# Layer 2 of a four-layer network on Trainium2: one set of transposes for logits and experts, bf16 counts, expert biases moved to the sparse stage

### Which function is being tuned?

```python
h_s = _experts_mlp(u, g_shared, W1_s, b1_s, W2_s, b2_s).sum(axis=-2)   # 2 shared experts, H = 512
scores = jax.nn.sigmoid(u @ centroids)                                 # 8 routed experts
gpk, i_topk = jax.lax.top_k(scores, K)                                 # K = 2
gk = gpk / scores.sum(axis=-1, keepdims=True)
routed_all = _experts_mlp(u, g_routed, W1_r, b1_r, W2_r, b2_r)
routed_topk = jnp.take_along_axis(routed_all, i_topk[..., None], axis=2)
h_r = (gk[..., None] * routed_topk).sum(axis=-2)
return u + h_s + h_r
# _experts_mlp: gelu(rmsnorm(x) * g @ W1 + b1) @ W2 + b2
```

### Which lines change?

The logits are computed from the transposed scaled rows, which the shared experts need as well, so the transposes and the copy of the rows that are only normalized go; the scale is divided out again in four tanh calls, one per tile, whose scale is the reciprocal (`inverse`, with a half in the router weights). The one-hots and counts are bf16, as are the two constant matrices that they are multiplied with. The routed experts' second biases are no longer multiplied with the turned gates (which go too), but added by VectorE to each tile's output in the sparse stage, from a copy of all eight in every partition. The shared bias is split in three bf16 parts and added by one product of 512 columns. The statistics of the rows are computed one turn earlier, which adds a turn ahead of the first. Buffers and loads follow; those lines are left out here.

```diff
-        ln_dve = Steps(sem("ln_dve"), [f"{x}{k}" for x in ("stats", "mean", "xn", "xr") for k in range(G)])
+        ln_dve = Steps(sem("ln_dve"), [f"{x}{k}" for x in ("stats", "mean") for k in range(G)])
+        xn_dve = Steps(sem("xn_dve"), [f"xn{k}" for k in range(G)])
+        xr_dve = Steps(sem("xr_dve"), [f"xr{k}" for k in range(G)] + ["inverse"])
         ln_pool = Steps(sem("ln_pool"), "var rstd sq mean2 meps r2")
-        xT_act = Steps(sem("xT_act"), "xnT xrT")
+        xT_act = Steps(sem("xT_act"), "xrT")
...
+            sp.dma_start(w.b2_all.rearrange("p e n -> p (e n)"),
+                         expert_bias.rearrange("(a e) n -> a (e n)", a=1).broadcast_to([P, K * P])).then_inc(b2_in, 16)
+            sp.wait_ge(b2_in, 16)
...
             def biases(b, u):
-                pe.wait_ge(gT_act.sem, gT_act.at(b, "gT"))
-                for k in range(G):
-                    mm = pe.matmul(m.F[u][:, P * k:P * k + P], w.gT[u][:, P * k:P * k + P], w.b2x[:, :],
-                                   start=False, stop=True, skip_group_check=True)
-                mm.then_inc(out_pe.sem, 1)
+                pe.wait_ge(const_dve.sem, const_dve.at(0, "low"))
+                pe.matmul(m.F[u][:, :].rearrange("p (k c) -> p k c", k=G), w.ones_b,
+                          w.b2_parts.unsqueeze(1).broadcast_to([P, G, P]),
+                          start=False, stop=True, skip_group_check=True).then_inc(out_pe.sem, 1)
 
             def count(t, b, u):
                 pe.wait_ge(R.sem, R.at(b, "onehots"))
                 if exists(b - 1):
                     pe.wait_ge(place_dve.sem, place_dve.at(b - 1, "counts"))
-                pe.matmul(m.O[:, 0:K * G], m.upto[:, :], w.ohs[:, :, :].rearrange("p k e -> p (k e)"),
+                pe.matmul(m.O[:, 0:K * G], w.upto_b, w.ohs[:, :, :].rearrange("p k e -> p (k e)"),
                           start=True, stop=False, skip_group_check=True)
-                pe.matmul(m.O[:, 0:K * G], m.ones[:, :], w.counts[:, :, :].rearrange("p k e -> p (k e)"),
+                pe.matmul(m.O[:, 0:K * G], w.ones_b, w.counts[:, :, :].rearrange("p k e -> p (k e)"),
                           start=False, stop=False, skip_group_check=True)
                 for j in range(1, G):
-                    mm = pe.matmul(m.O[:, K * j:K * G], m.ones[:, :],
+                    mm = pe.matmul(m.O[:, K * j:K * G], w.ones_b,
                                    w.ohs[:, 0:G - j, :].rearrange("p k e -> p (k e)"),
                                    start=False, stop=(j == G - 1), skip_group_check=True)
                 mm.then_inc(count_pe.sem, 1)
-
-            def gates_turned(t, b, u):
-                pe.wait_ge(R.sem, R.at(b, "weight"))
-                free = M.freed(t, "gT")
-                if free:
-                    pe.wait_ge(*free)
-                for k in range(G):
-                    mm = pe.transpose(m.M[0:K, P * k:P * k + P], w.weight[u][:, k, :], m.ident[:, :])
-                mm.then_inc(M.ready, 1)
...
                     if nxt is not None:
-                        if i == 3:
-                            pe.wait_ge(ln_dve.sem, ln_dve.at(nxt, f"xn{G - 1}"))
-                            free = M.freed(t, "xnT")
+                        if i == 4:
+                            pe.wait_ge(xr_dve.sem, xr_dve.at(nxt, f"xr{G - 1}"))
+                            free = M.freed(t, "xrT")
                             if free:
                                 pe.wait_ge(*free)
                             for k in range(G):
-                                mm = pe.transpose(m.M[:, P * k:P * k + P], w.xn[q][:, k, :], m.ident[:, :])
+                                mm = pe.transpose(m.M[:, P * k:P * k + P], w.xr[q][:, k, :], m.ident[:, :])
                             mm.then_inc(M.ready, 1)
                         if i == 5:
-                            pe.wait_ge(xT_act.sem, xT_act.at(nxt, "xnT"))
+                            pe.wait_ge(xT_act.sem, xT_act.at(nxt, "xrT"))
+                            pe.wait_ge(const_dve.sem, const_dve.at(0, "low"))
                             free = M.freed(t, "logit")
                             if free:
                                 pe.wait_ge(*free)
                             for k in range(G):
-                                mm = pe.matmul(m.M[:, K * k:K * k + K], w.xnT[:, P * k:P * k + P], w.router[:, :],
+                                mm = pe.matmul(m.M[:, K * k:K * k + K], w.xrT[q][:, P * k:P * k + P], w.router[:, :],
                                                start=True, stop=True)
                             mm.then_inc(M.ready, 1)
-                        if i == 6:
-                            pe.wait_ge(ln_dve.sem, ln_dve.at(nxt, f"xr{G - 1}"))
-                            if cur is not None:
-                                pe.wait_ge(place_dve.sem, place_dve.at(cur, "place"))
-                            for k in range(G):
-                                mm = pe.transpose(m.O[:, P * k:P * k + P], w.xr[q][:, k, :], m.ident[:, :])
-                            mm.then_inc(xrT_pe.sem, 1)
                 if cur is not None:
                     biases(cur, u)
-            turns(pe, body, count=PAIRS, start=-1)
+            turns(pe, body, count=PAIRS)
...
-                        if i == 1:
-                            act.wait_ge(M.ready, M.filled(t, "gT"))
-                            act.wait_ge(rows_dve.sem, rows_dve.at(0, "ones1"))
-                            if exists(cur - 2):
-                                act.wait_ge(out_pe.sem, out_pe.at(cur - 2, "base"))
-                            act.activation(w.gT[u][0:K, :], m.M[0:K, :], ACT.Copy).then_inc(gT_act.sem, 1)
                     if nxt is not None:
-                        if i == 3:
-                            act.wait_ge(M.ready, M.filled(t, "xnT"))
-                            act.activation(w.xnT, m.M[:, :], ACT.Copy).then_inc(xT_act.sem, 1)
+                        if i == 4:
+                            act.wait_ge(M.ready, M.filled(t, "xrT"))
+                            if exists(nxt - 2):
+                                act.wait_ge(in_pe.sem, in_pe.at(nxt - 2, f"c{CH - 1}"))
+                            act.activation(w.xrT[q], m.M[:, :], ACT.Copy).then_inc(xT_act.sem, 1)
                         if i == 5:
+                            act.wait_ge(xr_dve.sem, xr_dve.at(nxt, "inverse"))
                             act.wait_ge(M.ready, M.filled(t, "logit"))
                             if exists(nxt - 1):
                                 act.wait_ge(R.sem, R.at(nxt - 1, "weight"))
-                            act.activation(w.g_v0[:, :, :], m.M[:, 0:G * K].rearrange("p (k e) -> p k e", k=G),
-                                           ACT.Tanh, scale=0.5).then_inc(logit_act.sem, 1)
-                        if i == 6:
-                            act.wait_ge(xrT_pe.sem, xrT_pe.at(nxt, "xrT"))
-                            if exists(nxt - 2):
-                                act.wait_ge(in_pe.sem, in_pe.at(nxt - 2, f"c{CH - 1}"))
-                            act.activation(w.xrT[q], m.O[:, :], ACT.Copy).then_inc(xT_act.sem, 1)
-            turns(act, body, count=PAIRS, start=-1)
+                            for k in range(G):
+                                a = act.activation(w.g_v0[:, k, :], m.M[:, K * k:K * k + K], ACT.Tanh,
+                                                   scale=w.inverse[:, k:k + 1])
+                            a.then_inc(logit_act.sem, 1)
+            turns(act, body, count=PAIRS)
...
+            def constants():
+
+                C = const_dve
                 dve.memset(w.counts[:, :, :].rearrange("p k e -> p (k e)"), 0.0)
-                for gT in w.gT:
-                    dve.memset(gT, 0.0).then_inc(rows_dve.sem, 1)
-                dve.tensor_tensor(w.b2x[32:33, :], w.b2s[32:33, 0, :], w.b2s[32:33, 1, :], ALU.add)
-                dve.wait_ge(rows_dve.sem, rows_dve.at(0, "clear1"))
-                for gT in w.gT:
-                    dve.memset(gT[32:33, :], 1.0).then_inc(rows_dve.sem, 1)
+                dve.memset(w.ones_b, 1.0)
+                dve.tensor_copy(w.upto_b, m.upto[:, :])
+                dve.tensor_scalar(w.router[:, :], w.router[:, :], 0.5, None, ALU.mult)
+                dve.tensor_tensor(w.b2x[:, :], w.b2s[:, 0, :], w.b2s[:, 1, :], ALU.add).then_inc(C.sem, 1)
+                dve.wait_ge(C.sem, C.at(0, "sum"))
+                dve.tensor_copy(w.b2_parts, w.b2x[:, :]).then_inc(C.sem, 1)
+                dve.wait_ge(C.sem, C.at(0, "high"))
+                dve.tensor_tensor(w.b2x[:, :], w.b2x[:, :], w.b2_parts, ALU.subtract).then_inc(C.sem, 1)
+                dve.wait_ge(C.sem, C.at(0, "rest"))
+                dve.tensor_copy(w.b2_parts[32:33, :], w.b2x[32:33, :])
+                dve.tensor_copy(w.b2_parts[64:65, :], w.b2x[64:65, :]).then_inc(C.sem, 1)
+                dve.wait_ge(C.sem, C.at(0, "middle"))
```

(134 more changed lines are left out.)

3 lines of the change are left out of this document (removed).

### Where does the old version spend its time?

How to read it: one execution, slowest core, us unless ns; L and a number is a source line. 1 busy time by engine, 2 the same in 40 slices (tenths; PEclk the granted TensorE clock), 3 DMA queues, 4 the chain that set the end, 5 groups by cost and what they waited for, 6 DMA issues and landing times. The chain is left out here.

```text
span 1956.9 us, 42808 instructions
## 1 busy us (share of the span) xinstructions
PE 1591.2 (81%) x12584; PEld 1115.3 (57%) x12585; DVE 1146.8 (59%) x3797; ACT 897.2 (46%) x2117; POOL 580.8 (30%) x830
## 2 busy tenths in 40 slices
PE   0788888885999959998997598788874958888887
PEld 0555555552344436776996366565553745666665
DVE  3667777753565525443443577877772237778784
ACT  0456666661344433333553365555541314555554
POOL 0011111101344335652222243544443012333331
PEclk9899999996999988998998698988896978999999
DMA  6423222217960000001222533333311423444542
GB/s 223 98 60 72 65 65 65 65 34 210 290 209 1 1 1 23 28 27 45 62 62 77 140 90 89 90 85 85 85 30 40 127 57 87 104 90 89 108 87 50
DMA packets 213918, 162.06 MB, mean 83 GB/s; under 512 B 21981, under 2 KB 196927, under 8 KB 213414
## 3 DMA queue, kind: packets, MB, share of 16 engines
q1 hardware_dynamic: 197360, 134.01, 26.7%
q0 software_dynamic: 10496, 19.31, 4.0%
q10 hardware_dynamic: 5942, 7.24, 1.1%
HBM read 69.11 MB, written 92.80 MB: 83 GB/s over the span
## 5 line engine op out<-in xcount | busy, mean ns | idle before, releaser
L472 ACT ACTIVATE prob<-T 128x384 f32<-128x384 f32 (+1 forms) x768 | 363.8, 525 | 125.8 <-PE T L291 89.7
L250 PE MATMUL S<-tri,ident_b 128*128 128x256 bf16 x512 | 150.3, 294 | 104.2 <-DMA stack<-parts_dram 60.4
L574 DVE TENSOR_REDUCE rowmax<-S 128x1 f32<-128x128 f32 x512 | 144.6, 282 | 127.9 <-PE S L269 125.0
L575 DVE TENSOR_REDUCE rowmax<-S 128x1 f32<-128x256 f32 x512 | 211.3, 413 | 0.0
L577 DVE TENSOR_REDUCE rowmax<-S 128x2 f32<-128x512 f32 x256 | 164.4, 684 | 54.9 <-PE S L273 54.9
L313 PE MATMUL O<-prob,vaug 128*32 128x256 f32 (+1 forms) x3072 | 188.5, 365 | 1.4 <-ACT prob L472 1.4
L694 POOL TENSOR_TENSOR X<-X,gated 128x256 f32<-128x256 f32 (+1 forms) x48 | 35.2, 734 | 430.9 <-DVE gated L635 429.7
L269 PE MATMUL S<-stack 65*128 65x256 bf16 x512 | 149.1, 291 | 0.0
L250 PE MATMUL T<-tri,ident_b 128*128 128x256 bf16 x512 | 147.0, 287 | 1.6 <-DMA stack<-shift 1.0
L289 PE MATMUL T<-stack 128*128 128x256 bf16 x512 | 146.0, 285 | 0.0
L460 ACT ACTIVATE oTn<-O 128x256 f32<-128x256 f32 x192 | 73.5, 383 | 148.1 <-PE O L313 146.3
(11 more groups left out here) (404 smaller groups left out, 3967.9 us busy)
## 6 DMA issues: line engine op xcount, KB each, us to landing
stack<-parts_dram SPq DMA_DIRECT2D x192, 192.0 KB, 4.1
parts_dram<-parts SPq DMA_DIRECT2D x96, 192.0 KB, 2.3
sparse_x<-zeros SPq DMA_DIRECT2D x1, 16896.0 KB, 61.8
sparse_y<-zeros SPq DMA_DIRECT2D x1, 16896.0 KB, 121.9
parts_dram<-parts SPq DMA_DIRECT2D x96, 128.0 KB, 1.9
parts_dram<-parts SPq DMA_DIRECT2D x96, 64.0 KB, 1.6
prob<-sparse_x SPq DMA_DIRECT2D x72, 64.0 KB, 1.8
sparse_y<-prob POOLq DMA_DIRECT2D x72, 64.0 KB, 1.8
```

What stands on the lines that cost most here:

```text
L250: pe.matmul(bank[:, 0:384].rearrange("p (a c) -> p a c", a=3)[:, 0:3:2, :], m.ident_b[:, :], m.tri2[:, tri, :, :], start=True, stop=False, ...
L472: act.activation(m.prob[:, h % PRING, 0:W], m.T[h % 2][:, 0:W], ACT.Exp, scale=scale)\
L574: dve.tensor_reduce(m.rowmax[:, 0, h:h + 1], S[:, 0:128], AX.X, ALU.max)
L575: r = dve.tensor_reduce(m.rowmax[:, 1, h:h + 1], S[:, 128:384], AX.X, ALU.max)
```

### What were the times without the change?

| | |
|---|---|
| median of 3 runs | 1957.41 us |
| the profiled execution's own time | 1959.36 us |
| its span, granted TensorE clock | 1956.9 us, 0.917 |
| TensorE busy | 1591.2 us, 81% |
| VectorE busy | 1146.8 us, 59% |
| ScalarE busy | 897.2 us, 46% |
| GpSimd busy | 580.8 us, 30% |
| first to last matmul of the shared experts' outputs (L763) | 750.3 to 892.7 us |
| the 72 output copies of the sparse stage (L1189) | 909.5 to 1059.0 us |

### What happened to the run time?

Run time went down by 0.52%.

The changed kernel takes 1952.82 us (median of 13 runs), the one before 1958.96 us (13 runs, the three that gave 1957.41 us among them). The ratio is 0.9948, 95% interval 0.9928 to 0.9967: 10.2 us less by the ratio (6 to 14 us), 6.1 us less by the two medians, where 16 us were predicted. The point of the prediction was 1941 us, and the measured time lies 0.2 us inside the upper end of its range.

A forecast was written before the change was run, and what follows sets the result against it. The prediction took TensorE, without a gap, to bound the routing stage: 22 us saved over eight turns, less 4 at the start and 1.5 at the end, some 16 us less, giving 1941 us, range 1932 to 1953 us.

The forecast's parts named there:

- TensorE bounds the routing stage, and every product taken from it is time: Layer 2 routing stage: TensorE busy 37.40 of 37.40 us, so work it drops is time unless another engine becomes late.
- 2.8 us less per turn of four tiles: Routing stage: the savings on TensorE's products together, 2.8 us per turn, 22 us over eight turns.
- the four terms: Savings per routing turn: counts 0.9 us, turned gates 0.7, one set of four transposes 0.45, bias products 0.7.
- A start 4 us longer: Start of routing: second statistics, constants and four tanh instead of one stand ahead of the first counts, estimated 4 us.
- an end 1 to 2 us longer: End of routing: the last group's eight scatters on GpSimd no longer hide behind the shorter turn, 1 to 2 us.
- the sum: Routing savings less the longer start and end: 22 - 4 - 1.5, some 16 us less.
- No stall in the middle of the turn: Routing turn: scaled rows needed about 6.8 us in, VectorE's work ahead about 6.2; a small stall was called possible.
- The added bias and the second register load fit into VectorE's waits in the sparse stage: Sparse stage: both fit into VectorE's waits, with no time charged in the sum.
- The strongest way to the other side: Sparse stage: register load ahead of the output copy does not fit, 72 turns each 0.4 us longer, 29 us, 1970 us.

### Why was the prediction right about the routing stage and wrong about the sparse one?

**TensorE bounds the routing stage, and every product taken from it is time: right.** The forecast was 2.8 us less per turn of four tiles. Measured: 18.62 us per turn before, 15.77 after, 2.85 less, and 2.41 less in the last turn (a mean of 2.79). The 18.7 us that the prediction gave for a turn was half of a window of 37.40 us, which is a little more than two turns (37.24); nothing hung on it. TensorE is busy 31.16 of 31.16 us in a window of about two turns of the changed kernel. Of the four terms two can be read singly: the counts 0.53 us for 1.43, the bias product 0.38 for 1.16. The other two, no turned gates and one set of transposes, are what is left: 1.17 us, where 1.15 had been forecast.

**A start 4 us longer: right; an end 1 to 2 us longer: it did not come.** The first counts come 3.6 us later, but at the first bias product 1.5 us are left, since the first turn is shorter too. That saving had been counted among the eight turns already, so start and first turn together agree with the sum (2.8 saved against 4 lost is +1.2, measured +1.5). At the end the way from the last bias product to the first sparse output is 16.7 us for 16.6. The last of the eight scatters that were to stick out ends 1.1 us ahead of the last bias product (874.03 plus 0.97, and 876.16): they still hide. There the prediction had charged 1.5 us for nothing.

**No stall in the middle of the turn: right.** The scaled rows of the next group were said to be ready about 0.6 us ahead of their transposes. In a turn read from the trace they were ready 1.2 us ahead (at 804.70, with the transposes at 805.93). Six of the seven turns of the changed kernel have the same 15.77 us, the last, which prepares no group, 14.44, and the window has no gap of TensorE.

**The added bias and the second register load fit into VectorE's waits in the sparse stage: the step that failed.** It put both at nothing, without a row of that stage. VectorE's output step, which takes a tile's result to the buffer that is stored, was a copy and is now an add. From the first to the last, the 72 output steps span 157.2 us in place of 149.5, and these 7.7 us are the main cause that the gain is 10 us and not 18 (from the start of the routing stage to the last sparse output it is 325.8 us before, 315.7 after, and 307.7 with the output step put back to a plain copy). They come from what VectorE does for the output step and from nothing else: with that step put back to a plain copy and the routed experts' second biases left out, the rest of the change kept, the span is 149.5 us again. The second register load by itself is not it: with the load kept and a plain copy behind it, 149.9 us. Nor is the add longer than the copy: both 292 ns. What costs is above all the work between the end of the wait for the products and the add: an empty instruction that carries a wait, and 64 ns of register work for the address of the bias. They make the output step start 1.39 to 1.55 us after its products' start in place of 1.20 to 1.30, some 0.2 us later in each of the four turns of the loop.

**How far the 7.7 us can be divided up.** With the empty instruction alone added to the kernel before, the span rose from 149.5 to 151.8 us: 2.3 us. With the wait for the products moved behind the empty instruction, the same instructions otherwise, it fell from 157.2 to 154.4: 2.8 us. The other 2.6 us stand between the empty instruction alone and the same with an add of a fixed bias and no second load (154.4), though the output step is equally late in both (1.30 us). The difference is seen in the one turn of four that has the loop's branch, where the way from the output step to the weight copy is 1.26 us in the one and 1.47 in the other (1.36 in the changed kernel); why, stays open. Nor is the load quite free in the changed kernel: in one turn of four its check ends 0.07 us after the last of the output products, by their modelled ends, and there the add is 0.25 us later than the copy was, in the others 0.17 to 0.20. There the stream goes on 0.12 us after these ends in place of 0.04, which is an estimated 1.4 us at most in 18 such turns, and no run takes the load alone out of the changed kernel.

**How 0.2 us off the critical path came onto it.** VectorE's stream runs in order: output step, register load of the next expert (0.95 us from one step to the weight copy), weight copy, copy of the turned tile; then TensorE may start the next hidden products. Before the change TensorE started them on average 0.05 and 0.07 us after the tile copy in two turns of four, 0.15 and 0.31 us after it in the others; after the change 0.05 us in three of four. So VectorE, busy 43% of the stage (64.91 of 149.5 us), was already one of two engines that set the pace, with about 0.1 us of room (an estimate, from 0.15 against 0.05 us). TensorE's busy time does not tell it: 148.36 of 149.5 us before and 155.29 of 157.2 after, for the same products. The prediction took the length of VectorE's waits as room. The one for the products is 0.5 us (17.8 us over 35 turns before the change), and work ahead of its end is nearly free; but what stands behind its end moves the whole chain. The strongest way to the other side that the prediction named, 0.4 us per sparse turn from a register load that does not fit, was the right place with four times the size (7.7 us over 72 turns is 0.11 us each), and with the wrong instruction to blame.

**The number.** That 1952.82 us lies in the range of 1932 to 1953 us, by 0.2 us, is luck. It is 11.8 us above the point: 7.7 us are the sparse stage, less 1.4 us by which routing and its end were better than the sum; 1.5 us are the kernel before, whose median was 1958.96 us in 13 runs and 1957.41 in the three that the point was counted from; the other 4 us, the difference between the gain by the ratio and by the medians, belong to no step.

### What carries over to other kernels?

Where an engine waits and then does a short step, count what its instruction stream does between the end of the wait and the step (an empty instruction, an address from a register), and not the work ahead of the wait: here work that made the step 0.2 us late was most of a loss of 7.7 us in 72 turns, and 0.6 us of load ahead of the end of the wait, added alone, cost 0.4 us. Whether an engine with half of its time idle has room is read from its consumer: if the consumer starts 0.05 us after it, turn after turn, there is none. Compare like turns of a loop: the four of this one differ by up to 0.25 us in that distance. And a stage's own span (first to last start of one line) tells a change of 2 us apart, where the whole time of this kernel could not.

### What did the runs show of the hardware that was not expected?

- A register load with its operations and check held VectorE's instruction stream for about 0.6 us (0.59 on average) while the engine itself counts as idle, and the list of waits named another engine as the cause of that time.
- With the wait moved to the last place the register work for the address still ran only behind it: 1.31 us from the products to the add, where a plain copy had 1.20.
- The taken branch of VectorE's loop had 0.13 us behind it in the kernel before, with and without the empty instruction, and 0.12 with the plain copy, but 0.23 in the changed kernel and all others with an add or a second load. The cause is open. 16 such branches are 1.6 us at most.
- Code that no run touched, from the last sparse output to the end of the program, took between 891.9 and 921.5 us in the eight profiled executions. Whole times of single executions therefore say nothing on differences of a few microseconds; a full turn of the routing stage, 15.77 us, is the same to 0.01 us in all six that run its new code.
